# Sums of squares moved from ScalarE to VectorE in the feed-forward loop, and other PSUM banks for the attention transposes

## The edit

In the feed-forward loop the squares of z (two of 512 columns, f32) and of the GELU output (eight of 512 columns, bf16) go from ScalarE's `activation(Square)` to VectorE's `scalar_tensor_tensor` with `accum_out`, at the places where VectorE waited for ScalarE's. The squares that read PSUM (after Wo and after W2) stay on ScalarE, and the counts of `bSq` follow. In the attention loop the transposes of the normalized tile go to banks 2 and 3 of PSUM instead of 0 and 1, and the waits of TensorE change with that.

```diff
@@ VectorE, feed-forward loop
-                    v.wait_ge(SM["bSq"], 14 * j + 2)
+                    v.wait_ge(SM["bSq"], 4 * j + 2)
...
                     v.tensor_add(zv, bfv(B_XB, 1024), bfv(B_SCR, 1024)).then_inc(SM["bZ"], 1)
-                    v.wait_ge(SM["bSq"], 14 * j + 4)
+                    v.scalar_tensor_tensor(junk[:, :], f32v(B_Z, 512), 1.0,
+                                           f32v(B_Z, 512), ALU.mult, ALU.mult,
+                                           accum_out=c_h[:, 2:3])
+                    v.scalar_tensor_tensor(junk[:, :], f32v(B_Z + 1024, 512), 1.0,
+                                           f32v(B_Z + 1024, 512), ALU.mult, ALU.mult,
+                                           accum_out=c_h[:, 3:4])
                     v.tensor_add(c_ss[:], c_h[:, 2:3], c_h[:, 3:4])
...
                     v.wait_ge(SM["bGel"], 8 * (j + 1))
-                    v.wait_ge(SM["bSq"], 14 * j + 12)
+                    for c_ in range(8):
+                        hgc = bfv(B_HG + 512 * c_, 512)
+                        v.scalar_tensor_tensor(junk[:, :], hgc, 1.0, hgc,
+                                               ALU.mult, ALU.mult,
+                                               accum_out=c_h[:, c_:c_ + 1])
                     v.tensor_reduce(c_ss[:], c_h[:, 0:8], AX, ALU.add)
...
-                    v.wait_ge(SM["bSq"], 14 * j + 14)
+                    v.wait_ge(SM["bSq"], 4 * j + 4)
@@ ScalarE, attention loop
-                    s.activation(bfv(O_TT, 512), ps[0][:, :], ACT.Copy)
-                    s.activation(bfv(O_TT + 512, 512), ps[1][:, :],
+                    s.activation(bfv(O_TT, 512), ps[2][:, :], ACT.Copy)
+                    s.activation(bfv(O_TT + 512, 512), ps[3][:, :],
                                  ACT.Copy).then_inc(SM["aTTe"], 1)
@@ ScalarE, feed-forward loop
-                    s.wait_ge(SM["bZ"], j + 1)
-                    s.activation(junk[:, :], f32v(B_Z, 512), ACT.Square,
-                                 accum_out=c_h[:, 2:3]).then_inc(SM["bSq"], 1)
-                    s.activation(junk[:, :], f32v(B_Z + 1024, 512), ACT.Square,
-                                 accum_out=c_h[:, 3:4]).then_inc(SM["bSq"], 1)
...
                         s.activation(bfv(B_HG + 512 * ch, 512), ps[4 + ch % 2][:, :],
                                      ACT.Gelu, scale=q_m1[:, 0:1]).then_inc(SM["bGel"], 1)
-                        s.activation(junk[:, :], bfv(B_HG + 512 * ch, 512), ACT.Square,
-                                     accum_out=c_h[:, ch:ch + 1]).then_inc(SM["bSq"], 1)
@@ TensorE, attention loop
-                        t.wait_ge(SM["aDIV"], 4 * i)
-                        t.wait_ge(SM["aTTe"], i)
+                        t.wait_ge(SM["aQKVe"], 6 * i)
                     for q in range(8):
-                        ins = t.matmul(ps[q // 4][:, 128 * (q % 4):128 * (q % 4 + 1)],
+                        ins = t.matmul(ps[2 + q // 4][:, 128 * (q % 4):128 * (q % 4 + 1)],
...
-                        if b < 2:
-                            t.wait_ge(SM["aTTe"], i + 1)
+                        if b < 2 and i >= 1:
+                            t.wait_ge(SM["aDIV"], 4 * i)
```

More of the change, by code:

```diff
@@ L536, in _ @@
                     s.wait_ge(SM["bOut"], j)
-                    s.activation(junk[:, :], ps[0][:, :], ACT.Square, accum_out=c_h[:, 0:1]).then_inc(SM["bSq"], 1)
-                    s.activation(junk[:, :], ps[1][:, :], ACT.Square, accum_out=c_h[:, 1:2]).then_inc(SM["bSq"], 1)
+                    s.activation(junk[:, :], ps[0][:, :], ACT.Square,
+                                 accum_out=c_h[:, 0:1]).then_inc(SM["bSq"], 1)
+                    s.activation(junk[:, :], ps[1][:, :], ACT.Square,
+                                 accum_out=c_h[:, 1:2]).then_inc(SM["bSq"], 1)
                     s.wait_ge(SM["bYs"], 2 * j + 1)
@@ L627, in _ @@
                     s.wait_ge(SM["bW2"], 8 * (j + 1))
-                    s.activation(junk[:, :], ps[6][:, :], ACT.Square, accum_out=c_ss2[:, 0:1]).then_inc(SM["bSq"], 1)
-                    s.activation(junk[:, :], ps[7][:, :], ACT.Square, accum_out=c_mn[:, 0:1]).then_inc(SM["bSq"], 1)
+                    s.activation(junk[:, :], ps[6][:, :], ACT.Square,
+                                 accum_out=c_ss2[:, 0:1]).then_inc(SM["bSq"], 1)
+                    s.activation(junk[:, :], ps[7][:, :], ACT.Square,
+                                 accum_out=c_mn[:, 0:1]).then_inc(SM["bSq"], 1)
                     s.wait_ge(SM["bOs"], 2 * j + 1)
```

## The computation

```python
def bitlinear(x, w, b):
    xq = act_quant(rmsnorm(x))      # 8-bit rows: scale 127 / max|x|
    wq = weight_quant(w)            # -1, 0, 1 times mean|w|
    return jnp.einsum('bsd,fd->bsf', xq, wq) + b

def ffn(x, w1, b1, w2, b2):         # 1024 -> 4096 -> 1024
    h = jax.nn.gelu(bitlinear(x, w1, b1), approximate=False)
    return bitlinear(h, w2, b2)

x = x + layernorm(attn(layernorm(x), Wqkv, bqkv, Wo, bo))
x = x + layernorm(ffn(layernorm(x), w1, b1, w2, b2))
```

## Where the time went without the edit

| | us |
|---|---|
| time, median of 3 runs | 17602.67 (17600.61 to 17602.84) |
| the profiled execution: its own time | 17603.55 |
| its span on the slowest core | 17601.9 |
| TensorE busy (share of the span) | 5027.0 (29%) |
| VectorE busy | 6563.3 (37%) |
| ScalarE busy | 7761.2 (44%) |
| GpSimd busy | 2609.9 (15%) |
| granted TensorE clock, all cores | 0.644 |

### Its profile

How to read it: one execution, slowest core, us unless ns; L and a number is a source line. 1 busy time by engine, 2 the same in 40 slices (tenths; PEclk the granted TensorE clock), 3 DMA queues, 4 the chain that set the end, 5 groups by cost and what they waited for, 6 DMA issues and landing times.

```text
span 17601.9 us, 126379 instructions; the slowest of 8 cores (17568.5 to 17601.9 us)
## 1 busy us (share of the span) xinstructions
PE 5027.0 (29%) x22536; PEld 2191.7 (12%) x22920; DVE 6563.3 (37%) x12737; ACT 7761.2 (44%) x12484; POOL 2609.9 (15%) x4490
## 2 busy tenths in 40 slices
PE   1133333333332222222222222222222222222222
PEld 0011111111111111111111111011011111101101
DVE  2100000000002445445445445445444454454454
ACT  3422222222223455455455455455455455555454
POOL 0245555555552000000000000000000000000000
PEclk9965555556555666666666666666666666666666
DMA  4211111111111000000000000000000000000000
GB/s 134 70 30 23 23 23 22 23 24 22 23 23 31 8 5 5 8 5 5 8 5 5 8 5 5 8 5 5 8 5 6 7 5 7 6 5 8 5 5 6
DMA packets 204767, 279.13 MB, mean 16 GB/s; under 512 B 109712, under 2 KB 109728, under 8 KB 203984
## 3 DMA queue, kind: packets, MB, share of 16 engines
q0 software_dynamic: 157904, 128.40, 4.7%
q1 hardware_dynamic: 46080, 142.63, 2.6%
HBM read 176.36 MB, written 58.72 MB: 13 GB/s over the span
## 4 chain that ended last, share of the span: by engine, by line
PE 25%; ACT 25%; DVE 23%; issue 11%; POOL 11%; DMA 2%; DVEq 1%; ACTq 1%; SPq 0%; POOLq 0%
ACT arena L55 22%; DVE arena L55 14%; PE ps L812 7%; PE ps L788 6%; PE ps L697 5%; POOL arena L841 3%; POOL arena L843 3%; POOL arena L845 3%; DVE c_mx L55 2%; PE ps L769 2%; ACT junk L55 2%; DVE c_sum L55 2%; DVE c_t L55 1%; PE ps L785 1%; ACT L55 1%
## 5 line engine op out<-in xcount | busy, mean ns | idle before, releaser
L55 DVE SCALAR_TENSOR_TENSOR arena<-arena 128x512 f32<-128x512 bf16 (+1 forms) x5760 | 3986.4, 692 | 1688.6 <-ACT arena L55 1296.7
L55 ACT ACTIVATE arena<-arena,m128c 128x512 bf16<-128x512 f32 x5120 | 3695.4, 722 | 755.8 <-DVE arena L55 479.9
L55 ACT ACTIVATE arena<-ps 128x512 bf16<-128x512 f32 (+3 forms) x3072 | 1583.5, 515 | 4880.5 <-PE ps L710 1920.6
L812 PE MATMUL ps<-arena 128*128 128x512 bf16 x3968 | 1275.3, 474 | 3516.4 <-ACT arena L55 3502.2
L861 POOL DMA_DIRECT2D out<-arena x64 | 34.0, 532 | 11997.9 <-DVE arena L55 11620.1
L55 DVE TENSOR_TENSOR arena<-arena,mask4b 128x512 bf16<-128x512 bf16 x256 | 108.9, 425 | 3809.3 <-ACT arena L55 3808.7
L788 PE MATMUL ps<-arena 128*128 128x512 bf16 x4032 | 1088.2, 415 | 3.4
L841 POOL DMA_DIRECT2D arena<-arena x1024 | 857.5, 837 | 1285.0 <-ACT arena L55 1264.5
L55 ACT ACTIVATE arena<-arena,c_cb,c_ca 128x512 f32<-128x512 bf16 (+1 forms) x640 | 520.0, 812 | 980.1 <-DVE arena L55 548.4
L812 PEld LDWEIGHTS ps<-arena 128*128 128x128 bf16 x4096 | 429.8, 113 | 4135.7 <-issue 3921.1
L845 POOL DMA_DIRECT2D arena<-arena x1024 | 879.8, 859 | 0.0
(11 more groups left out here) (119 smaller groups left out, 6550.6 us busy)
## 6 DMA issues: line engine op xcount, KB each, us to landing
arena<-w SPq DMA_DIRECT2D x128, 512.0 KB, 3.9
arena<-arena POOLq DMA_DIRECT2D x3072, 16.0 KB, 2.3
arena<-x SPq DMA_DIRECT2D x64, 512.0 KB, 3.6
out<-arena POOLq DMA_DIRECT2D x64, 512.0 KB, 2.9
oscr<-arena POOLq DMA_DIRECT2D x1024, 16.0 KB, 1.8
arena<-x POOLq DMA_DIRECT2D x64, 256.0 KB, 5.0
arena<-oscr SPq DMA_DIRECT2D x64, 256.0 KB, 2.6
arena<-wq SPq DMA_DIRECT2D x24, 512.0 KB, 3.5
```

The source lines that it names most:

```text
L55: ins = fn(*a, **k)
L812: ins = t.matmul(ps[6 + ch][:, :], bfv(B_VQT + 512 * (cch % 2) + 128 * qi, 128), bfv(O_W2T + 1024 * kt + 512 * ch, 512), start=False, stop ...
```

## Expected

The prediction took TensorE to pace the GELU stage, with VectorE's moved squares exposed behind the last GELU. Its sum was 17603 + 409 + 4 = 18016 us; it forecast 18010 us, range 17925 to 18115.

## Timing with the edit

Slower: a run takes 2.3% more time than it did.

The kernel became slower: 18000.02 us (median; 17996.10 to 18004.01) against 17602.76 us, a ratio of 1.0226 with a 95% interval of 1.0215 to 1.0237, or +397 us. The forecast was 18010 us in a range of 17925 to 18115.

The account below looks back on a forecast made before the run.

Parts of the forecast that it names:

- In the GELU stage TensorE sets the pace: Feed-forward loop, eight GELU chunks: TensorE sets the pace; only the last ScalarE square is exposed, 0.98 us before the reduce.
- The rival: GELU stage: ScalarE's squares set the pace, eight fewer return 420 us, about 17600 us; chances 0.01 faster, 0.02 the same.
- VectorE's wait for the eighth GELU exposes all eight: Behind the last GELU: eight VectorE squares run one after another, 7.37 us in place of 0.98, +409 us.
- A step of 0.90 us: VectorE's row of GELU squares: 0.81 us an operation plus about 0.10 us accumulator read-out, eight taking 7.2 us.
- The 358 us: VectorE's row of GELU squares: total added time if the accumulator read-out is not visible, +358 us.
- The squares of z, +4 us: Feed-forward loop, z's add to VectorE's next step: two VectorE squares take 1.9 us in place of 1.85, +4 us.
- Nothing else moves: Stages behind the moved squares, such as the W2 matmuls: the sum holds no term for them.
- Other banks and a weaker wait change nothing in the attention loop: Attention loop: transposes wait for ScalarE's normalized tile, not the divisions, so the edit changes nothing.

## Afterwards

### Why the prediction was right, and where its sum was off

The prediction said that the kernel gets slower by 407 us (its terms add up to 413), nearly all from eight squares that VectorE forms in a row behind the last GELU. It got slower by 397 us, and for that reason: **eight squares that had run in the shadow of TensorE's matmuls now stand in a row on the path, 5.64 us an iteration and 361 us in all, and the delay costs the stage of the W2 matmuls behind it another 77 us through TensorE's clock.** With those eight squares back on ScalarE and the rest of the change kept, the kernel took 17572.6 us, 427 us less than the changed one.

Point by point:

- *In the GELU stage TensorE sets the pace, so ScalarE's squares were free there.* Right. From the third GELU on they end 2.15 us apart with the squares on ScalarE or on VectorE; only ScalarE's idle time ahead of each grew, from 0.65 to 1.46 us. The rival, that ScalarE's squares pace the stage and fewer of them give 420 us back, held for the first three GELUs alone (they ended 1.60 and 1.74 us apart, then 1.07 and 2.19) and was worth 0.08 us an iteration (14.77 to 14.69 us), 5 us in all.
- *VectorE's wait for the eighth GELU exposes all eight.* Right, and it is the wait, not the engine: with the squares on VectorE but each waiting for its own GELU, the kernel took 17595.1 us, within 0.1% of before (17603.2 us) though 22 us above the kernel with those squares on ScalarE. With four of the eight behind the last GELU it took 17788.6 us.
- *A step of 0.90 us, since the accumulator has to be read out.* This term was too large. The read-out is an instruction of its own (0.08 us), but it starts 0.07 us before the square has ended, and the step is 0.804 us, against 0.81 us for the operations without one. The exposed stretch grew by 5.64 us, not by 6.4: 361 us, not 409. The 358 us that the prediction gave for a hidden read-out was the better sum (it goes with a step of 0.80 us; the 0.81 us that the prediction had read gives 363). It was wrong to take ScalarE's 0.10 us for VectorE's.
- *The squares of z, +4 us.* They came out at -8 us (9.54 to 9.42 us from the sums after Wo to the sums of z), by the same step: two hand-overs between ScalarE and VectorE are saved, and two squares take 1.61 us. (The prediction's own 0.05 us an iteration comes to 3 us.)
- *Nothing else moves.* The prediction took the stages behind the delay as unchanged. That was wrong in the stage of the W2 matmuls: 98.20 to 99.41 us, 77 us that no term held. TensorE's mean for a W2 matmul rose from 478 to 497 ns, mostly because 37 more of 512 groups of eight ran at 1.2 GHz. A kernel with the same stretch of 6.62 us made by operations whose results nobody uses, and the eight GELU squares left on ScalarE, took 17989.4 us with a mean of 498 ns: the delay by itself does it. The stage of the Wo matmuls got shorter by 0.16 us an iteration (10 us), and TensorE's busy time there fell by 10 us; that was not followed.
- *Other banks and a weaker wait change nothing in the attention loop.* Nearly right. Alone they took the median down by 12.5 us (17592.4 us, interval of the ratio 0.9983 to 1.0002). In the traces the attention loop is 19 us shorter on the mean of the eight cores (4518.4 to 4499.3 us from the first to the last store of its output), and 18 to 20 us shorter in every other trace with this edit. On core 3, where it is 10.5 us shorter, TensorE's wait ahead of the transposes fell by 6.8 us and the busy time of the q, k and v matmuls by 5.1 us (879.1 to 874.0 us). Another 5 us lie ahead of the first of these stores (1000.2 to 995.1 us), mostly in the prologue; its code is the same, and this time runs from 979 to 1002 us in the other traces, so those 5 us are scatter.

So the total came out within 10 us partly by luck: a step priced too high (48 us), a clock loss left out (77 us), and small gains left out (z, the attention loop, the prologue, the Wo and GELU stages, together some 50 us) nearly cancelled. What was sure from the trace was the sign and the size of the row of squares.

Why the iterations with the delay meet the lower clock more often is open. The loss did not grow in proportion to the delay (56 us for 2.49 us, 77 to 84 us for 5.64 us), and the runs show only which groups ran at which level.

### What to carry to other kernels

Before work goes to a less busy engine, look at when that engine may start it: a wait for the last of eight producers turns eight hidden operations into a row on the path, while eight waits for one producer each keep them hidden (18000 against 17595 us here, with the same operations on the same engine). Busy shares are no help with that; the idle time that stays ahead of the first moved operation (22 us here) shows it. And a stretch that grows while TensorE is idle can change the clock at which the next stage runs (77 us here, a fifth of what the squares cost by themselves), so the sum should hold a term for that, or a wider range.

### What the runs showed of the hardware

- VectorE reads an accumulator out at no visible cost: the step of a square with `accum_out` is 0.804 us, against 0.81 us for the chained multiply-adds without. The type of the operands makes no difference either. These are groups of the trace after by form (busy us, mean ns); the first multiplies two bf16 operands, the second two f32 ones, and the third joins a bf16 and an f32 operand without an accumulator:

```profile
L55 DVE SCALAR_TENSOR_TENSOR junk<-arena 128x512 bf16<-128x512 bf16 x512 | 354.3, 692 | 1467.9 <-ACT arena L55 1420.1 <-DVE junk L55 1.4
L55 DVE SCALAR_TENSOR_TENSOR junk<-arena 128x512 bf16<-128x512 f32 x128 | 88.6, 692 | 13.7 <-DVE arena L55 0.5
L55 DVE SCALAR_TENSOR_TENSOR arena<-arena 128x512 f32<-128x512 bf16 x5120 | 3543.8, 692 | 1620.9 <-ACT arena L55 1294.6 <-DVE arena L55 18.8
L55 DVE TENSOR_TENSOR arena<-arena,mask4b 128x512 bf16<-128x512 bf16 x256 | 108.9, 425 | 3795.8 <-ACT arena L55 3795.1 <-DVE arena L55 0.3
```

  The Trainium skill, in "Vector Engine (DVE) Microarchitecture Reference", section "Points that are easy to get wrong", says of `S2S2D2_STT`, its name for this form, that "two non-bf16 SBUF sources halves throughput"; the 692 ns for two f32 and for two bf16 sources do not bear that out (in the squares both sources are the same tensor). The Trainium skill, in "VectorE: DVE Perf Modes", section "The perf-mode tier table", gives `tensor_tensor` twice the rate in bf16, and the last line has 425 ns for a bf16 mask multiply of the same width; the table has no row for `scalar_tensor_tensor`, which shows no such gain here.
- TensorE's clock in one and the same stage depended on a delay ahead of it: with 0.97 to 0.99, 3.48 and 6.62 to 6.63 us from the last GELU's end to the sum of the squares, 205 to 210, 227 and 247 to 249 of 512 groups of W2 matmuls ran at 1.2 GHz on core 3. The other cores have the same order (205 to 217, 235 to 236 and 247 to 255). In all 64 iterations the first, third and fifth groups, each behind 16.2 to 17.5 us without a matmul, ran at the lower level, and the last two always at the higher one. The Trainium skill, in "TensorE: Matmul & The Clock Gate", section "What's actually happening", says that the throttled state is the default and that activity releases it. The trace agrees: the groups behind a long pause are all slow, and the last two, close behind other groups, all fast.
